# Column order of the K and V weights and buffering of x in the first stage of a fused attention and gated-FFN kernel

### What does this kernel compute?

```python
xn = (x - mean) / sqrt(var + 1e-5)                       # per row of 1024
q, k, v = xn @ Wq + bq, xn @ Wk + bk, xn @ Wv + bv       # 16 heads of 64
s = q @ k.T / 8 + slope[h] * (key - query)               # ALiBi, no causal mask
attn = softmax(s) @ v @ Wo + bo
h = silu(xn @ w1.T * s1) * (xn @ w2.T * s2)              # 1024 -> 4096
h = gelu(h @ h1.T * c1); h = gelu(h @ h2.T * c2)         # 4096 -> 4096
out = x + attn + h @ w3.T * c3                           # 4096 -> 1024
```

### What does the change do?

Wv and Wk are loaded in three column parts each instead of two halves: pairs 6 and 7 (256 columns), pairs 4 and 5 (256 columns), and pairs 0 to 3 (512 columns). The units of the first four tiles are split to match: their V units first cover pairs 6 and 7 alone, and follow for pairs 4 and 5 after tiles 6 and 7; the K units of pairs 7 and 6 stay after tile 5, those of pairs 5 and 4 move to tile 7. SyncE issues the first seven x loads one after the other, with no wait for weights between them, and GpSimd issues the part of pairs 0 to 3 after the ninth XV copy without waiting for earlier weights. From tile 14 on x goes round six buffers instead of three. ScalarE does a Sqrt on `eps` as its first instruction, and VectorE normalises tile 0 before it takes the statistics of tile 2.

```diff
-SLOT_OF = [i % 7 if i < 14 else (i - 14) % 3 for i in range(NKT)]
+SLOT_OF = [i % 7 if i < 14 else (i - 14) % 6 for i in range(NKT)]
...
+def part(P):
+    return 0 if P < 4 else P // 2 - 1
 
 AFTER = [[] for _ in range(NKT)]
-for _i in range(2, NKT):
+for _i in range(6, NKT):
     AFTER[_i] = tile_units(33 - _i)
+for _t in range(4):
+    AFTER[_t + 2] = [("V", 31 - _t, 6, 8)]
+AFTER[5] = AFTER[5] + k_units(7, 1)[:2]
+AFTER[6] = [("V", 31, 4, 6), ("V", 30, 4, 6)] + AFTER[6]
+AFTER[7] = [("V", 29, 4, 6), ("V", 28, 4, 6)] + AFTER[7] + k_units(7, 1)[2:]
...
                 if kind == "V":
                     kt, pa, pb = a, b, c
-                    e.wait_ge(l_wv[pa // 4], 16)
+                    e.wait_ge(l_wv[part(pa)], 16)
+                    if part(pa) != part(pb - 1):
+                        e.wait_ge(l_wv[part(pb - 1)], 16)
...
-                    e.wait_ge(l_wk[P // 4], 16)
+                    e.wait_ge(l_wk[part(P)], 16)
...
+        e.wait_ge(s_eps, 1)
+        e.activation(eps[:, 1:2], eps[:, 0:1], AF.Sqrt, bias=0.0, scale=1.0)
         e.wait_ge(l_cv, 16)
...
-        e.memset(eps[:, :], EPS)
+        e.memset(eps[:, 0:1], EPS).then_inc(s_eps, 1)
         e.memset(idf[:, :], 1.0).then_inc(s_idf, 1)
-        for i in range(3):
-            statistics(i)
-        for i in range(2):
-            normalise(i)
+        statistics(0)
+        statistics(1)
+        normalise(0)
+        statistics(2)
+        normalise(1)
...
-        def load_kv_weights(hf):
-            c = slice(512 * hf, 512 * hf + 512)
-            e.dma_start(Wv[:, :, c], WD["Wv"][:, c].rearrange("(d p) j -> p d j", p=128)).then_inc(l_wv[hf], 16)
-            e.dma_start(Wk[:, :, c], WD["Wk"][:, c].rearrange("(d p) j -> p d j", p=128)).then_inc(l_wk[hf], 16)
-
+        def load_kv_weights(k):
+            c = (slice(0, 512), slice(512, 768), slice(768, 1024))[k]
+            e.dma_start(Wv[:, :, c], WD["Wv"][:, c].rearrange("(d p) j -> p d j", p=128)).then_inc(l_wv[k], 16)
+            e.dma_start(Wk[:, :, c], WD["Wk"][:, c].rearrange("(d p) j -> p d j", p=128)).then_inc(l_wk[k], 16)
+
+        load_kv_weights(2)
         load_kv_weights(1)
         for q, (n, kt) in enumerate(VUNITS):
...
-            if q == 3:
-                e.wait_ge(l_wv[1], 16)
-                e.wait_ge(l_wk[1], 16)
+            if q == 8:
                 load_kv_weights(0)
...
         e.dma_start(cv[:, :], cvec).then_inc(l_cv, 16)
-        for i in range(4):
+        for i in range(7):
             load_x(i)
-        e.wait_ge(l_wv[1], 16)
-        load_x(4)
-        e.wait_ge(l_wk[1], 16)
-        load_x(5)
-        load_x(6)
         for i in range(NKT):
             if SLOT_NEXT[i] is not None:
                 e.wait_ge(s_ap, i + 1)
                 load_x(SLOT_NEXT[i])
```

More of the change, by code:

```diff
@@ L221, in build_nc @@
     st = sb("st", [128, 4, 16], F32, TAB_AT + 3360)
-    eps = sb("eps", [128, 1], F32, TAB_AT + 3616)
+    eps = sb("eps", [128, 2], F32, TAB_AT + 3616)
     xin = [sb(f"xin{i}", [128, 1024], F32, DYN_AT + 4096 * i if i < 3 else XIN_AT + 2048 + 4096 * (i - 3))
@@ L270, in build_nc @@
     l_x = [sem(f"l_x{i}") for i in range(7)]
-    l_wv = [sem(f"l_wv{i}") for i in range(2)]
-    l_wk = [sem(f"l_wk{i}") for i in range(2)]
+    l_wv = [sem(f"l_wv{i}") for i in range(3)]
+    l_wk = [sem(f"l_wk{i}") for i in range(3)]
     l_wq, l_wo = sem("l_wq"), sem("l_wo")
@@ L282, in build_nc @@
     l_o = [[sem(f"l_o{hf}_{i}") for i in range(2)] for hf in range(2)]
-    s_idf, s_sel, s_idb = sem("s_idf"), sem("s_sel"), sem("s_idb")
+    s_eps, s_idf, s_sel, s_idb = sem("s_eps"), sem("s_idf"), sem("s_sel"), sem("s_idb")
     s_bn, s_ag, s_sd, s_rc, s_ap = sem("s_bn"), sem("s_ag"), sem("s_sd"), sem("s_rc"), sem("s_ap")
```

### What did one profiled run look like?

One profiled execution on the slowest core, in us unless ns is written; L12 is line 12 of the kernel. 1 busy time (PEld: TensorE's weight loads), 2 busy tenths in 40 slices (PEclk: granted clock), 3 DMA queues, 4 the chain that ended last, 5 costly groups with the idle time before them and its releaser, 6 DMA issues.

```text
span 2852.9 us, 58858 instructions; the slowest of 8 cores (2831.6 to 2852.9 us)
## 1 busy us (share of the span) xinstructions
PE 2779.5 (97%) x20516; PEld 1659.0 (58%) x20516; DVE 1445.1 (51%) x2666; ACT 1294.5 (45%) x2312; POOL 347.8 (12%) x573
## 2 busy tenths in 40 slices
PE   6999999999999989999999999999999999999998
PEld 3544444444444446666666656666666566666665
DVE  5522232222323256666666655665665656666664
ACT  3538888888888823223223122332332123233231
POOL 3310001001010011111110111111110111111101
PEclk9999999999999999999999999999999999999999
DMA  8595666666654698787777998888888998788767
GB/s 186 134 162 92 86 88 87 87 88 85 83 83 65 142 109 137 126 132 128 126 132 133 214 140 126 131 130 126 131 130 209 128 147 133 128 133 131 127 137 102
DMA packets 132875, 356.23 MB, mean 125 GB/s; under 512 B 30704, under 2 KB 53360, under 8 KB 132208
## 3 DMA queue, kind: packets, MB, share of 16 engines
q0 software_dynamic: 80352, 268.47, 65.7%
q1 hardware_dynamic: 49936, 72.84, 10.3%
q10 hardware_dynamic: 2304, 11.17, 1.2%
HBM read 570.53 MB, written 50.33 MB: 218 GB/s over the span
## 4 chain that ended last, share of the span: by engine, by line
PE 90%; DMA 5%; ACT 2%; issue 1%; DVE 1%; POOL 0%; DVEq 0%; POOLq 0%; ACTq 0%; SPq 0%
PE PS L510 59%; PE PS L411 16%; PE PS L426 5%; PE PS L442 4%; DMA W<-h1sl 3%; PE PS L389 2%; PE PS L408 2%; PE PS L370 1%; PE PS L360 1%; ACT eT L580 1%; DMA out<-AC 1%; DMA xin<-xk 1%; DMA Wv<-Wv 1%; ACT Q L569 0%; PE PS L348 0%
## 5 line engine op out<-in xcount | busy, mean ns | idle before, releaser
L599 ACT ACTIVATE ROW<-ROW,cv 128x342 f32<-128x342 f32 (+1 forms) x384 | 223.6, 582 | 977.9 <-DVE ROW L802 977.9
L580 ACT ACTIVATE eT<-PS,p 128x512 bf16<-128x512 f32 x972 | 594.4, 697 | 99.1 <-PE PS L426 95.0
L411 PE MATMUL PS<-XN,W 128*128 128x512 bf16 x2048 | 562.6, 381 | 5.5 <-DVE TH L716 1.7
L510 PE MATMUL PS<-Bh,W 128*128 128x342 bf16 (+1 forms) x2688 | 406.3, 309 | 6.3 <-DMA W<-h1sl 6.3
L510 PE MATMUL PS<-Ah,W 128*128 128x342 bf16 (+1 forms) x2496 | 376.6, 309 | 6.2 <-DMA W<-h1sl 6.2
L510 PEld LDWEIGHTS PS<-Bh,W 128*128 128x128 bf16 x2688 | 262.2, 98 | 140.5 <-issue 7.0
L510 PEld LDWEIGHTS PS<-Ah,W 128*128 128x128 bf16 x2496 | 243.4, 98 | 130.1 <-issue 6.5
L510 PE MATMUL PS<-Bt,W 128*128 128x342 bf16 (+1 forms) x1792 | 282.6, 309 | 7.5 <-DMA W<-h1sl 7.5
L716 DVE SCALAR_TENSOR_TENSOR TH<-TH,PS 128x512 f32<-128x512 f32 x128 | 87.8, 686 | 396.2 <-ACT TH L560 392.3
L510 PE MATMUL PS<-Bt,X 128*128 128x342 bf16 (+1 forms) x1792 | 282.0, 309 | 0.9 <-DVE X L788 0.9
L442 PEld LDWEIGHTS PS<-V,eT 128*128 128x128 bf16 x3888 | 189.9, 97 | 125.6 <-issue 1.2
(11 more groups left out here) (87 smaller groups left out, 2562.4 us busy)
## 6 DMA issues: line engine op xcount, KB each, us to landing
W<-h1sl POOLq DMA_DIRECT2D x192, 512.0 KB, 8.0
W<-h2sl POOLq DMA_DIRECT2D x192, 512.0 KB, 7.5
W<-w POOLq DMA_DIRECT2D x64, 512.0 KB, 7.8
W<-w_d SPq DMA_DIRECT2D x48, 512.0 KB, 7.2
xin<-xk SPq DMA_DIRECT2D x32, 512.0 KB, 6.5
w_d<-w3sl POOLq DMA_DIRECT2D x8, 1024.0 KB, 15.4
out<-AC POOLq DMA_DIRECT2D x32, 256.0 KB, 4.9
h_d<-HO SPq DMA_DIRECT2D x64, 85.5 KB
```

The source lines that it names most:

```text
L411: t = e.matmul(bank, W12[j % NW12][:, 0 if kind == "w1" else 1, i, :], own(i, tc), start=(i == 0), stop=(i == 7))
L510: m = e.matmul(bank[:, 0:n], W[r][:, c, :], ops[PRODUCTS[r]][:, c, 0:n], start=(c == 0), stop=(c == 15))
L580: e.activation(eT[(n + k) % 8][:, :], BK[RING[M_OF[n + k] % 4]], AF.Exp, bias=p2[:, h * 32 + kt:h * 32 + kt + 1], scale=0.125).then_inc(s_ ...
L599: e.activation(R_[:, 0:n], R_[:, 0:n], AF.Gelu, bias=0.0, scale=cv[:, c0:c0 + 1]).then_inc(s_ac, 1)
```

### How fast was the old version?

| | us |
|---|---|
| median of 3 executions | 2854.74 |
| their range | 2850.32 to 2856.27 |
| the profiled execution, own time | 2854.45 |
| its span on the slowest core (core 3) | 2852.9 |
| spans of all cores | 2831.6 to 2852.9 |
| TensorE (PE) matmuls busy | 2779.5 (97%) |
| VectorE (DVE) busy | 1445.1 (51%) |
| ScalarE (ACT) busy | 1294.5 (45%) |

### What happened to the run time?

The changed kernel is slower by 0.53%, some 15 us; no gain shows.

What follows compares the result with a forecast made beforehand. First stage bound by arriving loads, TensorE the limit behind it. Start 5 us, table load 0, six buffers 3, less perhaps 0.5 for smaller V units: 7.5 us off 2854.7, so 2847 us, 8 times in 10 between 2841 and 2854.

Steps and rivals of the forecast that it cites:

- behind the stage nothing changes: After the first stage: nothing was to change and TensorE is the limit, so the 7.5 us saved should reach the end.
- the waits for x: After 114 us, with Wq's load slowing x: TensorE loses 4 us with three buffers; six should save 3 of these.
- strongest rival: First stage: 256-column parts land some 8 us later beside seven x loads, TensorE waits for the middle part: 2859 us; slower 0.06.
- The start: First V and K units: x loads in a row and smaller column parts bring TensorE's full flow 3 to 6 us ahead: 5 us.
- x tile 4 would be ready earlier: Start of the first stage: tile 4 was to be at VectorE some 6 us earlier.
- the bytes ahead of 30 us stay the same: Loads of the first 30 us: same bytes as before, with the DMA engines already 0.91 busy there.
- the order improves, not the rate: Loads of the first 30 us: the gain was to come from their order, not from a higher DMA rate.
- Moving the table load: Chain of the first tile: the 1.28 us table load leaves it, but the weights hide it: 0.
- TensorE is the limit behind the first stage: After the first stage: TensorE limits the kernel, so the sum of 7.5 us should reach the end.

### Why was the prediction wrong?

**The outcome and its cause.** A gain of 7.5 us was forecast, to 2847 us in a range of 2841 to 2854, and the kernel became 0.53% slower (1.0034 to 1.0071), about 15 us. The cause is the six x buffers. They let SyncE finish its x loads earlier, and what stands next in its queue, eight DRAM-to-DRAM copies of 1 MB, starts at 124 to 129 us instead of 138 to 145 us. That is while Wq is loading. Wq takes 54 to 77 us instead of 22 to 25, and TensorE waits for it 10 to 33 us on every core. Three runs show it. With one wait that holds the copies until Wq has landed, the changed kernel takes 0.9997 of before; with three buffers again, 1.0006; and the kernel before with six buffers alone takes 1.0033 (1.0016 to 1.0050).

**The step that failed: "behind the stage nothing changes".** The forecast counted 3 us for what the buffers remove, the waits for x, and nothing for what they move: it held that behind the first stage nothing changes. In fact the copies came 16 us earlier (mean over the cores, 126.3 instead of 142.3 us) and Q waited for Wq up to 33 us. Wq's landing was in the trace of the kernel before: issued at 114.33 us, 24.4 us to landing, and the copies issued at 141.98 us, only 3 us behind it. The margin of Wq to its use at 164 us was 25 us, which looked safe, but it held only as long as the copies came after. The forecast's strongest rival, 2859 us by a late middle column part of Wv and Wk, was not it either: the wait for Wv's middle part was 1.95 us on the slowest core and at most 1.02 us on the others, and 4 us of loss were named where 15 came.

**Why the copies hurt that much.** The two queues, SyncE's with the copies and GpSimd's with the weights, take turns on the DMA engines packet by packet. In the stretch from 130 to 161 us, on core 4 of the changed kernel, both moved about 460 packets, but SyncE's held 5.10 MB and the weights' 0.94 MB. From 161 to 180 us they moved 84 and 85 packets, with 2.69 MB and 0.17 MB. With the same 8 MB copied from the same time on, but in rows of 2 KB, Wq took 21 to 35 us, and the kernel 0.9997 of before; the two queues still moved equal counts, 366 and 368 from 130 to 140 us on core 2. So the size of the packets was the cause, not the number of bytes to copy. (In that run the issue of the copies was also spread over 26 to 51 us instead of 5.) The Trainium skill, "DMA: Bandwidth & Descriptors", section "Queues, rings and completion order", says that each engine goes round the queue rows that have work and changes only after a whole packet. The trace agrees: 457 and 464 packets.

**The six buffers: 3 us forecast, and found where they were looked for.** Between 120 and 150 us TensorE was idle 4.0 us before and 0.4 us in the changed kernel (the profiled slowest cores, 3 and 4). With the copies held back, the kernel before with six buffers took 0.9984 of its time (0.9970 to 0.9998), 4.6 us less (0.6 to 8.5 us). This part of the change is a gain as soon as the copies do not meet Wq.

**The start: 5 us forecast, at most 2.9 us there, and none at the end.** The forecast that x tile 4 would be ready earlier held: normalised at 20.61 us instead of 28.95 us. What it left out is that seven x loads now run beside the weights from the first microsecond on. The first V unit (eight matmuls of a tile with columns of Wv) began at 25.72 us instead of 19.37 us, although it needs only half the columns. (On core 3 before, the copy of the tile that the unit reads ended at 19.30 us, 0.2 us behind the landing of Wv; on the other seven cores Wv came last.) With the weights in halves and the seven x loads in a row it began later still, at 28 to 30 us, so it is the x loads that push it back. The forecast had said that the bytes ahead of 30 us stay the same and that the order improves, not the rate. Neither held. The rate of the first 30 us rose from 193 to 240 GB/s, and it went to x. Before, core 3 (queue, kind: packets, MB, share of the 16 engines; q0 carries the weights, q1 x):

```profile
q0 software_dynamic: 2080, 2.10, 50.4%
q1 hardware_dynamic: 1118, 3.70, 40.9%
```

and changed, core 4:

```profile
q1 hardware_dynamic: 1860, 6.37, 74.2%
q0 software_dynamic: 1601, 0.81, 22.8%
```

The weights had moved 0.81 MB by then instead of 2.10 MB, in packets of 0.5 KB beside packets of 3.4 KB: x came sooner and the weights later, and the V units need both. With the copies held back until Wq has landed, once in the changed kernel and once in the kernel before with six buffers, the new start brought Q forward by 2.9 us (157.3 against 160.2 us, means over the cores). At the end the two kernels are at 0.9997 (0.9984 to 1.0009) and 0.9984 (0.9970 to 0.9998) of before, so the start gives nothing that can be measured. Moving the table load was forecast at 0 and was not run alone.

**Why waits of 10 to 33 us cost only 15.** With six buffers alone the loss is one of the slowest core, and not of the average core: over the executions that the ratio uses, the average core took 2836.3 us, beside 2836.6 us of the kernel before on the same chip; but the slowest and the fastest core lay 41.7 us apart instead of 16.8, and the slowest took 2855.2 us instead of 2844.8. In the changed kernel they lay 41.6 us apart as well. So a good part of what the waits take is given back later. The wide layers and the last one, from their first matmul to the last, took 1791 to 1801 us per core before and 1771 to 1785 us in the changed kernel. The row of core 3 before, and of core 4 after, for that stretch (PE busy is the second number behind the stretch):

```profile
1042.10:2843.00 1800.90, 1780.02 (x12096) 1179.17 (x12095) 1101.83 (x2038) 520.13 (x1020) 226.88 (x409) 0.99 0.84 137
```

```profile
1067.00:2851.60 1784.60, 1774.02 (x12097) 1177.08 (x12095) 1101.05 (x2038) 518.26 (x1020) 227.40 (x409) 1.00 0.79 138
```

TensorE is idle 20.9 us in the first and 10.6 us in the second. In the page of the profile, its waits for the layers' weights shrank as well. Before:

```profile
L510 PE MATMUL PS<-Bh,W 128*128 128x342 bf16 (+1 forms) x2688 | 406.3, 309 | 6.3 <-DMA W<-h1sl 6.3
L510 PE MATMUL PS<-Bt,W 128*128 128x342 bf16 (+1 forms) x1792 | 282.6, 309 | 7.5 <-DMA W<-h1sl 7.5
```

and after:

```profile
L520 PE MATMUL PS<-Bh,W 128*128 128x342 bf16 (+1 forms) x2688 | 405.3, 309 | 4.6 <-DMA W<-h1sl 4.6
L520 PE MATMUL PS<-Bt,W 128*128 128x342 bf16 (+1 forms) x1792 | 280.4, 308 | 0.0
```

The unequal waits for Wq had also spread the cores: they entered the layers within 31 us of each other (1039.6 to 1070.6) instead of 17 us (1031.8 to 1049.0). With six buffers alone they entered within 42 us (1032.5 to 1074.9), and the stretch took 1769 to 1782 us. Not all of the difference belongs to the waits: with the copies held back in the changed kernel, where no core waits for Wq, the cores entered within 14 us, and the stretch took 1779 to 1794 us. That cores which load the same weights at different times wait less for them would explain both, but no run tested it.

**A second step that was not borne out, and what stays open.** The forecast also held that TensorE is the limit behind the first stage, so that what is saved there reaches the end. With the copies held back, the changed kernel began Q at 157.3 us on average over the cores, where the kernel before had begun it at 164.9 us. That is 7.6 us, as much as was forecast in all, and yet its time is 0.9997 of before (0.9984 to 1.0009, a gain of at most 4.6 us). That it comes so near to the forecast's 7.5 us is luck, as the start gave at most 2.9 of its 5 us there and the buffers more than their 3. The profile of the kernel before was taken at another time than the others, and that kernel took 2852.9 us then and 2846.6 us beside the experiments, which may be part of it. But two kernels timed side by side show the same: the changed kernel with three buffers began Q at 163.2 us, 5.9 us later than with six buffers and the copies held back, and the ratios, 1.0006 (0.9991 to 1.0021) and 0.9997, differ by less than their intervals. Where the rest goes was not found.

### What carries over to other kernels?

More buffers move everything that stands behind the loads in the same queue, so read the queue on past the last load and ask what else will be in flight when the next transfer starts. Where a large copy without a deadline shares the DMA engines with a load that has one, let it wait for that load, or cut it into rows as short as the load's packets; the rows kept SyncE busy with issuing for 26 to 51 us here, which matters if something stands behind them. In front of the first matmul, more x loads in a row are not free: the weights pay for them. And where the slowest core counts, look at how far a change drives the cores apart, not only at the core that waits longest.

### What did the runs show of the hardware?

- A contiguous copy from DRAM to DRAM moved in packets of 32 KB beside weight packets of 2 KB (2.69 MB in 84 packets, 0.17 MB in 85), and the load of 2 MB of bf16 weights slowed from 22 to 25 us to 54 to 77 us. In rows of 2 KB, the same copy left it at 21 to 35 us, and took 26 to 51 us to issue instead of 5.
- After 32.7 us without work TensorE's granted clock was at the lower of its two levels, and 0.60 of full speed over the first 6 us of Q; one Q matmul then took up to 634 ns instead of 379. Q as a whole lasted 57.3 us (194.2 to 251.5, first to last start) instead of 55.0 us.
